# Four graph layers on eight cores: projections of all heads at once, stacked by DMA

## The chip, the cores and the metric

The kernel runs on the eight cores of one Trainium2 chip. Each core takes one of the eight graphs of the batch and runs the same program; no core talks to another. The time is that of the device in microseconds, of the slowest core. A core has the engines PE (TensorE), DVE (VectorE), ACT (ScalarE), POOL (GpSimd) and SP (SyncE, which here only issues DMAs), a memory of 128 partitions (SBUF) and eight banks of 128 x 512 float32 into which PE writes (PSUM).

## What is computed

A graph has 1024 nodes of 128 features and a mask adj (1024 x 1024). Four layers follow each other, each with `x = layernorm(x + layer(x, adj))`. Layer 0 and layer 1 are attention with four heads of 32 features, and only they are touched:

```python
# layer 0: keys in chunks of 128; softmax within each chunk, contexts summed over the eight chunks
scores = clip(q @ k.T / sqrt(32), -10, 10); scores = where(mask == 0, -10, scores)
attn = softmax(scores, over the 128 keys of a chunk)
ctx = sum over chunks of attn @ v
out = layernorm(ctx @ Wo.T + bo + x) * gamma + beta
# layer 1: softmax over all 1024 keys
scores = where(adj == 0, -inf, q @ k.T / sqrt(32)); attn = softmax(scores)
out = (attn @ v) @ wo.T + bo
```

with `q = x @ Wq.T + bq` and so on for k and v. Layers 2 and 3 are graph attention with additive scores.

## The kernel before

The program is written engine by engine; each engine works through its own queue in order, and semaphores tie the queues together. Nodes are cut into two halves c (512 each, `cut(c)`) and eight blocks of 128. Stage s of a name like xT(s, c) is the layer whose input it is.

**Precision by stacks.** Scores are products of float32r operands; to keep precision each operand is split into a high part and a low part (the rest). ACT makes the high part from PSUM with its bias (`pair_high`, `head_high`), DVE the low part (`pair_low`, `head_low`). In layer 0 the keys of a head are stacked, high over low, on 64 rows (k0), so that two heads (a pair) fill 128 rows; queries are repeated on 64 rows, high in qs[:, g], low in qs[:, 2 + g]. The projections therefore use weights in which each head's columns are repeated (`wide0`), and there are eight of them, PAIR_STEPS (half, q or k, pair). In layer 1 a head's stack has three times 32 rows (STACK1): queries high, high, low against keys high, low, high. PE projects each head three times, into three groups of rows of one bank (`project_head`, sixteen of them: HEAD_STEPS), and the copies land on the right rows at once. The last four, queries of half 1, are spread through layer 1's loop (LATE1 = 4, 6, 8, 12).

**Layer 0's loop.** Sixteen steps n (QUADS): half c = n // 8 of the queries against key block j = n % 8, four heads. Per step:
- PE: `pair(n, g)`, g = 0, 1: four matmuls each, 64 rows x 512 columns, into banks 2g and 2g + 1; `contexts0(n)` into bank 4 or 5 (alternating), `sums0(n)` into bank 6. In a turn of PE's loop: pair(n+1, 0), contexts0(n-1), pair(n+1, 1), sums0(n-1).
- DVE: `clip(n, g)` (L1364, clip and mask of two heads, 128 x 1024), `normalise0(n-3)` (L1378), in the first half the block's mask `mask0` (L1356).
- ACT: `reciprocal0(n-2)` (logarithm of the sums, L653, and exponential of its negative, L656), two `exp0` (L646).
- POOL: adds the normalised chunks up (L502), and loads adj_n.

Projections and values that are due later stand in the loop at steps LATE0 and VALUES0_AT; the first half's residual, norms and output projection (`contract(1, 0)`, `add_x`, `statistics`, `centred`, `scaled`, `norm`) stand at steps 11 to 14, with roots by POOL.

**Between the layers.** PE: project(1, 0) (values), project_head 0 to 7 of half 0, in between contract(1, 1); DVE: the low parts, between them residual and norms of half 1, then eight masks of layer 1 (mask_n, L1443); then turn_x(1, 1), xT(1, 1), project_head 8, 9, `scores1(0)`, 10, 11. POOL, once all clips are done, reloads mask_t (eight DMAs, L520), then waits for each mask of layer 1 and makes from it the mask of the maxima of layers 2 and 3 (L523), then mask_t anew (L526), its diagonals (L529, L533), and then `power(2, "", 0)`, the reciprocal root of the norm of stage 2, half 0 (L491, L494).

**Layer 1's loop.** Thirty-two units n (query block n // 4, head n % 4): PE `scores1(n+1)` (L982), transposes `turn1(n-2)` (L992), contexts of earlier units (L1002); DVE `maxima1(n)` (L1453) and half of the copies (L1460); ACT exponential (L711) and the other half (L688). At n = 24 and 25 (TURN2 - 2, TURN2 - 1) DVE does residual and norm of stage 2, half 0 (L1335 is the norm).

## Time and profile before

| | us |
|---|---|
| median of 3 runs | 360.76 (360.37 to 361.02) |
| the profiled execution | 361.76 |
| its span, slowest core (2) | 360.0 |
| spans of the eight cores | 354.7 to 360.0 |
| mean granted clock of PE, cores | 0.922 to 0.935 |
| busy: PE, DVE, ACT, POOL | 297.0, 277.9, 220.2, 122.8 |

The span is counted from the first to the last instruction of the slowest core; the remaining 1.8 us of the profiled execution lie around it. Times of rows are from the span's start. A row of a timeline has start, length, engine, line, operation, what is written from what, shapes, the number of instructions that were merged, and in brackets the idle time before it and what ended it. A float32 matmul has two records, a float32r one (the score products) one. "PEclk" is the share of full speed (2.4 GHz) that was granted: 0.5 is the low level, 1.2 GHz, and a value between is a mean over a stretch with both.

### The profile page before, as it was taken

The numbers are of one execution on the slowest core, as the hardware profiler recorded it, in microseconds if no ns is written. First come the engines' busy times: TensorE is split into PE (matmuls) and PEld (weight loads), VectorE is DVE, ScalarE is ACT, GpSimd is POOL, SyncE is SP. The second block draws the span as 40 slices with busy tenths as digits, with TensorE's granted clock in tenths as the row PEclk, the third lists the DMA queues.
The fourth block names the chain that finished last, engine by engine and source line by source line (L and its number), as shares of the span: only waits on it lengthen the run. The fifth ranks groups of instructions, "written<-read, shape, count | busy, mean of one in ns | idle before, by whom it ended". The sixth has DMA issues, their size and how long they took to land.

```text
span 360.0 us, 5893 instructions; the slowest of 8 cores (354.7 to 360.0 us)
## 1 busy us (share of the span) xinstructions
PE 297.0 (83%) x2062; PEld 152.4 (42%) x2062; DVE 277.9 (77%) x637; ACT 220.2 (61%) x359; POOL 122.8 (34%) x121
## 2 busy tenths in 40 slices
PE   3779999868827799999899669995888789899950
PEld 1323223313211557777677536993432222333320
DVE  3887999994895689999984856268928988877656
ACT  2447888866525488887584217643196678788521
POOL 2820454634629999999110001000000900001100
PEclk9969999989967999999999658999599999999995
DMA  5870345100580000000000000000024030100001
GB/s 111 136 141 10 58 64 92 24 0 3 83 150 0 0 3 2 3 2 2 0 2 3 2 0 1 2 0 5 2 53 125 1 119 1 58 2 0 1 0 58
DMA packets 10994, 11.87 MB, mean 33 GB/s; under 512 B 4403, under 2 KB 6963, under 8 KB 10966
## 3 DMA queue, kind: packets, MB, share of 16 engines
q0 software_dynamic: 3456, 6.29, 11.1%
q1 hardware_dynamic: 7078, 5.01, 5.2%
q10 hardware_dynamic: 432, 0.20, 0.3%
q8 instruction: 16, 0.26, 0.3%
q14 instruction: 12, 0.10, 0.1%
HBM read 17.19 MB, written 0.59 MB: 49 GB/s over the span
## 4 chain that ended last, share of the span: by engine, by line
PE 58%; DVE 20%; issue 10%; ACT 7%; DMA 3%; DVEq 0%; ACTq 0%; SPq 0%
PE ps L992 7%; PE ps L982 5%; PE ps L893 5%; PE ps L1124 5%; PE ps L1002 4%; PE ps L1113 4%; PE ps L903 4%; PE ps L911 3%; PE ps L872 3%; PE ps L1078 3%; PE ps L1093 3%; DVE vf L1290 2%; DVE arena L1364 2%; DVE bns L1313 2%; PE ps L824 2%
## 5 line engine op out<-in xcount | busy, mean ns | idle before, releaser
L742 ACT ACTIVATE arena<-mask_n,cols 128x512 f32<-128x512 f32 x38 | 27.2, 721 | 25.4 <-DVE mask_n L1539 25.4
L1453 DVE CUSTOM_DVE_ANT_0 arena<-ps,mask_n 128x1024 f32<-128x1024 f32 x32 | 39.0, 1217 | 3.4 <-PE ps L982 3.2
L711 ACT ACTIVATE arena<-arena,shmx 128x1024 f32<-128x1024 f32 x32 | 36.8, 1148 | 6.5 <-DVE shmx L1453 5.8
L1364 DVE SCALAR_TENSOR_TENSOR arena<-ps,mask_t 128x1024 f32<-128x1024 f32 x32 | 38.2, 1214 | 0.4 <-PE ps L893 0.3
L1078 PE MATMUL ps<-mask_t,ident_b 128*128 128x512 bf16 x80 | 31.4, 393 | 8.5 <-ACT ps L729 8.5
L646 ACT ACTIVATE arena<-arena 128x1024 f32<-128x1024 f32 x32 | 32.3, 1046 | 6.5 <-DVE arena L1364 6.4
L992 PE MATMUL ps<-ident,arena 128*128 128x128 f32 x256 | 33.7, 274 | 0.3 <-ACT arena L688 0.3
L1124 PE MATMUL ps<-arena,v 128*33 128x512 f32 x128 | 33.5, 604 | 0.0
L523 POOL TENSOR_SCALAR adj_n<-adj_n 128x1024 bf16<-128x1024 bf16 x8 | 29.4, 3673 | 10.1 <-DVE mask_n L1443 9.5
L1290 DVE CUSTOM_DVE_ANT_0 vf<-qs,adj_n 128x1024 bf16<-128x1024 f32 x24 | 29.1, 1224 | 4.0 <-DMA qs<-row_d 3.0
L992 PEld LDWEIGHTS ps<-ident,arena 128*128 128x128 f32 x256 | 29.2, 140 | 5.9 <-issue 2.1
L502 POOL TENSOR_TENSOR cT<-cT,arena 128x512 f32<-128x512 f32 x14 | 17.9, 1275 | 39.7 <-DVE arena L1378 39.7
L893 PE MATMUL ps<-qs,k 64*128 64x512 f32 x128 | 25.1, 472 | 7.1 <-DVE arena L1364 4.9
L526 POOL TENSOR_SCALAR mask_t<-mask_t 128x1024 bf16<-128x1024 bf16 x8 | 29.0, 3630 | 0.6
L982 PE MATMUL ps<-ks,qs 96*128 96x512 f32 x64 | 23.7, 452 | 5.4 <-DVE ks L1245 3.3
L742 ACT ACTIVATE arena<-ps,cols 128x512 f32<-128x512 f32 x42 | 27.9, 668 | 0.0
L1093 PE MATMUL ps<-rowst,sel 128*128 128x512 f32 x48 | 27.4, 599 | 0.0
L1460 DVE COPY arena<-ps 128x512 f32<-128x512 f32 x32 | 22.0, 688 | 6.8 <-PE ps L992 6.6
L688 ACT ACTIVATE arena<-ps 128x512 f32<-128x512 f32 x32 | 19.0, 595 | 12.5 <-PE ps L992 12.2
L1539 DVE SCALAR_TENSOR_TENSOR mask_n<-ks,cols,ps 128x512 f32<-128x512 f32 x25 | 18.3, 744 | 10.5 <-PE ps L1093 7.0
L1078 PEld LDWEIGHTS ps<-mask_t,ident_b 128*128 128x128 bf16 x80 | 8.3, 104 | 39.2 <-ACT ps L729 16.0
L893 PEld LDWEIGHTS ps<-qs,k 64*128 64x128 f32 x128 | 10.3, 198 | 32.5 <-DVE arena L1364 18.7
(156 smaller groups left out, 589.1 us busy)
## 6 DMA issues: line engine op xcount, KB each, us to landing
mask_t<-in_adj_t POOLq DMA_DIRECT2D x16, 256.0 KB, 7.9
adj_n<-in_adj_n POOLq DMA_DIRECT2D x8, 256.0 KB, 3.6
qs<-row_d SPq DMA_DIRECT2D x3, 512.0 KB, 6.1
ks<-row_d SPq DMA_DIRECT2D x3, 512.0 KB, 4.2
x<-in_x SPq DMA_DIRECT2D x2, 256.0 KB, 5.5
out<-x SPq DMA_DIRECT2D x2, 256.0 KB, 2.2
wts<-in_wts SPq DMA_DIRECT2D x1, 448.0 KB, 3.3
qs<-nshift SPq DMA_DIRECT2D x16, 0.5 KB, 2.0
```

The lines of the kernel that those rows point to most:

```text
L646: act.activation(prob0[:, n % 3, 2 * g:2 * g + 2, :], arg0[:, (2 * n + g) % 3, :, :], ACT.Exp, scale=2.0 * CLIP).then_inc(s_exp0, 1)
L711: act.activation(prob1[:, n % RING1, :], prob1[:, n % RING1, :], ACT.Exp, scale=-1.0, bias=shmx[:, n % 4:n % 4 + 1], accum_out=den[:, n:n ...
L742: act.activation(prob[:, r, :], src, ACT.Exp, bias=bias).then_inc(s_exp[layer], 1)
L893: mm = pe.matmul(ps[:, 2 * g + r, :], k0[rows, g, j * P:(j + 1) * P], qs[rows, 2 * low + g, cut(c)], start=low == 0, stop=low == 1)
L982: mm = pe.matmul(ps[:, 2 * (n % 2) + k, :], qs[0:3 * D, h, i * P:(i + 1) * P], ks[0:3 * D, h, cut(k)], start=True, stop=True)
L992: mm = pe.transpose(ps[:, 4 + k, m * P:(m + 1) * P], prob1[:, n % RING1, j * P:(j + 1) * P], ident[:, :])
L1078: pe.matmul(bank, ident_b[:, :], mask_t[:, j, cut(c)], start=opens, stop=False, skip_group_check=True)
L1093: pe.matmul(ps[:, r, :], sel[:, :], rows_of[layer][n][:, cut(c)], start=False, stop=True, skip_group_check=True).then_inc(s_score[layer], 1)
L1124: pe.matmul(ps[ODD * k:ODD * k + W3, 6 + c, :], v3[:, n, j + k, :], prob[:, (s + k) % DEEP, :], start=j == 0, stop=j == BLOCKS - 2, skip_g ...
L1290: dve.tensor_tensor_reduce(junk[:, maxima[layer][0] % 2, 0:terms.shape[1]], terms, mask, 1.0, LOWEST, ALU.add, ALU.max, accum_out=to).then ...
L1364: dve.scalar_tensor_tensor(arg0[:, (2 * n + g) % 3, :, :], ps[:, 2 * g:2 * g + 2, :], -0.5, mask_t[:, j, cut(c)].unsqueeze(1).to_broadcast ...
L1453: dve.tensor_tensor_reduce(prob1[:, n % RING1, :], pf[:, 2 * (n % 2) * HALF:(2 * (n % 2) + 2) * HALF], mask_n[:, i, :], 1.0, -LEAST, ALU.a ...
```

## The change

**Layer 0.** Projections are four instead of eight, STEPS0 (half, q or k), of all four heads at once with the plain weights. Keys' high and low parts lie in k0[:, 0] and k0[:, 1], queries' in qs[:, 2] and qs[:, 3], head h on rows 32h to 32h + 31. Scores are three products (PRODUCTS0: high by high, high by low, low by high) of four heads each, on 32 rows, in four row groups (`scores0`), into three slots of two banks that are used in turn (`slot0`); sums go to bank 7, contexts to bank 6. PE's turn is now scores0(n+1), sums0(n-1), contexts0(n-1); a context waits for the normalise before it. DVE normalises n-2 instead of n-3, behind both clips. Whatever needs a bank beside these takes bank 7 and waits for the logarithm before (`s_log`): project(0, 1), project_step(3), the weights' product, contract(1, 0), turn_x(1, 0). The last chunk of half 1 is not added up by POOL; contract(1, 1) takes it as a second operand. The masks of layer 1 move from behind the norms into DVE's steps 15 and 16 (seven of eight) and the eighth before the last norm.

**Layer 1.** The sixteen project_head become four project_flat (FLAT1: half and k or q), all heads at once, one matmul of 128 x 128 by 512 each; ACT and DVE split the result into high and low in a buffer of two places (flat). SP then copies every head's 32 rows to their three places in ks or qs, each copy one DMA of 32 partitions x 2 KB (64 KB), twelve for each flat. The keys of half 1 are copied head by head with a semaphore for each head (s_headed), so that scores1 of head 0 starts when its three copies have landed. POOL's reload of mask_t waits for the copies of half 0's keys and queries, on top of the clips. project(1, 1) stands ahead of scores1(0), and flat 3 (queries of half 1) at n = 4 of the loop.

```diff
-LATE1 = (4, 6, 8, 12)
+FLAT1 = ((0, "k"), (0, "q"), (1, "k"), (1, "q"))
+LATE1 = 4
-LATE0 = {1: 4, 2: 5, 4: 6, 5: 7}
-VALUES0_AT = 3
+STEPS0 = ((0, "k"), (0, "q"), (1, "k"), (1, "q"))
+PRODUCTS0 = ((0, 0), (0, 1), (1, 0))
+SLOTS0 = 3
+LATE0 = {1: 2, 3: 3}
+VALUES0_AT = 2
+WEIGHTS_AT = BLOCKS + 1
+CONTRACT_AT = BLOCKS + 3
+FOLD_AT = IB
+MASKS_AT = {QUADS - 1: (0, 4), QUADS: (4, 7)}
+TURN_AT = BLOCKS + 7
...
+            for f, (c, name) in enumerate(FLAT1):
+                to = ks if name == "k" else qs
+                if (c, name) == (1, "k"):
+                    sp.wait_ge(s_flat_hi, f + 1)
+                    for h in range(H):
+                        for r, low in ((0, 0), (2, 0), (1, 1)):
+                            if h == 0 and low:
+                                sp.wait_ge(s_flat_lo, f + 1)
+                            sp.dma_start(ks[D * r:D * r + D, h, cut(1)].bitcast(F32),
+                                         flat[D * h:D * h + D, f % 2, low, :].bitcast(F32)).then_inc(s_headed[h], 16)
+                    continue
+                for low in range(2):
+                    sp.wait_ge((s_flat_lo if low else s_flat_hi), f + 1)
+                    for h in range(H):
+                        for r, stack in enumerate(STACK1):
+                            if stack["qk".index(name)] == low:
+                                sp.dma_start(to[D * r:D * r + D, h, cut(c)].bitcast(F32),
+                                             flat[D * h:D * h + D, f % 2, low, :].bitcast(F32)).then_inc(s_stacked[f], 16)
...
             pool.wait_ge(s_clip, 2 * QUADS)
+            pool.wait_ge(s_stacked[1], 16 * H * len(STACK1))
             for j in range(BLOCKS):
                 pool.dma_start(mask_t[:, j, :], t["adj_t"][j * P:(j + 1) * P, :]).then_inc(s_at_again, 16)
...
+            def flat_high(f):
+                act.wait_ge(s_flat_ps, f + 1)
+                if f == 2:
+                    act.wait_ge(s_stacked[0], 16 * H * len(STACK1))
+                if f == 3:
+                    act.wait_ge(s_stacked[1], 16 * H * len(STACK1))
+                act.activation(flat[:, f % 2, 0, :], ps[:, flat_bank(f), :], ACT.Identity,
+                               bias=bcol[:, 2 + (FLAT1[f][1] == "k"), 0:1]).then_inc(s_flat_hi, 1)
...
+                need(pe, s_clip, 2 * n - 1)
+                for low_k, low_q in PRODUCTS0:
+                    for h in range(H):
+                        rows = slice(D * h, D * h + D)
+                        mm = pe.matmul(ps[:, 2 * slot0(n, h // 2) + h % 2, :], k0[rows, low_k, j * P:(j + 1) * P],
+                                       qs[rows, 2 + low_q, cut(c)], start=(low_k, low_q) == PRODUCTS0[0],
+                                       stop=(low_k, low_q) == PRODUCTS0[-1])
+                mm.then_inc(s_score0, 1)
...
             pe.wait_ge(s_clip, 2 * QUADS)
-            for e in range(3):
-                project_head(e)
+            for f in range(2):
+                project_flat(f)
             contract(1, 1)
-            for e in range(3, 8):
-                project_head(e)
             turn_x(1, 1)
 
             pe.wait_ge(s_ev["v"], ev("v", 1, 0))
-            project_head(8)
-            project_head(9)
+            project_flat(2)
+            project(1, 1)
...
-                if i in (0, IB):
-                    pe.wait_ge(s_head_lo, head_at(1, "q" if i else "k", h) + 1)
+                if i == 0:
+                    pe.wait_ge(s_headed[h], 16 * len(STACK1))
+                if n == 0:
+                    for f in range(2):
+                        pe.wait_ge(s_stacked[f], 16 * H * len(STACK1))
+                if n == H * IB:
+                    pe.wait_ge(s_stacked[3], 16 * H * len(STACK1))
```

## Rows read from the trace of the kernel before

**Rows 1.** The chain that ended last, by engine, from the page
```profile
PE 58%; DVE 20%; issue 10%; ACT 7%; DMA 3%; DVEq 0%; ACTq 0%; SPq 0%
```

**Rows 2.** Timeline of PE in layer 0; columns as told above
```profile
59.70 0.73 PE L893 MATMUL ps<-qs,k 64*128 64x512 f32 x4
...
60.37 1.06 PE L903 MATMUL ps<-arena,vf 128*32 128x512 f32 x8
...
63.02 0.73 PE L893 MATMUL ps<-qs,k 64*128 64x512 f32 x4
```

**Rows 3.** Timeline of ACT and DVE, layer 0, one step
```profile
49.18 0.60 ACT L653 ACTIVATE arena<-ps 128x512 f32<-128x512 f32 x1 [0.33 <-PE ps L911]
...
50.35 1.99 ACT L646 ACTIVATE arena<-arena 128x1024 f32<-128x1024 f32 x2
...
50.48 0.69 DVE L1378 TENSOR_TENSOR arena<-ps,arena 128x512 f32<-128x512 f32 x1 [0.29 <-ACT arena L656]
...
51.09 2.35 DVE L1364 SCALAR_TENSOR_TENSOR arena<-ps,mask_t 128x1024 f32<-128x1024 f32 x2
```

**Rows 4.** Timeline of DVE, norm chain of half 1 and masks of layer 1
```profile
93.53 0.69 DVE L1324 TENSOR_TENSOR w<-ps,x 128x512 f32<-128x512 f32 x1 [0.53 <-PE ps L805]
...
96.76 0.74 DVE L1245 SCALAR_TENSOR_TENSOR ks<-ps,bcol,ks 32x512 fp32r<-32x512 f32 x1
...
105.07 3.61 DVE L1443 TENSOR_SCALAR mask_n<-adj_n 128x1024 bf16<-128x1024 bf16 x8
```

**Rows 5.** Timeline of DVE, first and fifth maximum of layer 1
```profile
111.93 1.22 DVE L1453 CUSTOM_DVE_ANT_0 arena<-ps,mask_n 128x1024 f32<-128x1024 f32 x1 [1.51 <-PE ps L982]
...
124.49 1.21 DVE L1453 CUSTOM_DVE_ANT_0 arena<-ps,mask_n 128x1024 f32<-128x1024 f32 x1
```

**Rows 6.** Timeline of POOL, masks and the root of stage 2
```profile
105.59 29.94 POOL L523 TENSOR_SCALAR adj_n<-adj_n 128x1024 bf16<-128x1024 bf16 x8 [9.51 <-DVE mask_n L1443]
...
167.18 3.13 POOL L533 TENSOR_TENSOR mask_t<-mask_t,anti 128x128 bf16<-128x128 bf16 x8
...
175.35 0.23 POOL L491 TENSOR_SCALAR rstd<-mv 128x4 f32<-128x4 f32 x1 [5.04 <-DVE mv L1316]
...
175.67 1.05 POOL L494 TENSOR_TENSOR rstd<-rstd,expo 128x4 f32<-128x4 f32 x1
```

**Rows 7.** Timeline of DVE, norm of stage 2, half 0
```profile
177.05 1.11 DVE L1335 TENSOR_SCALAR x<-w,mv,rstd 128x128 f32<-128x128 f32 x4
```

**Rows 8.** Timeline of PE and DVE, ramp of layer 0
```profile
6.96 5.19 PE L860 MATMUL ps<-xT,arena 128*128 128x512 f32 x8 [0.78 <-ACT xT L555]
...
9.91 1.52 DVE L1234 SCALAR_TENSOR_TENSOR k<-ps,bcol,k 32x512 fp32r<-32x512 f32 x2 [2.26 <-ACT k L562]
...
15.69 1.23 DVE L1364 SCALAR_TENSOR_TENSOR arena<-ps,mask_t 128x1024 f32<-128x1024 f32 x1
```

**Rows 9.** Windows: stretch, length, busy time of each engine, clock, DMA share, GB/s
```profile
20.00:30.00 10.00, 9.37 (x36) 2.65 (x40) 6.56 (x9) 5.08 (x9) 0.39 (x3) 0.66 0.46 110
...
105.00:125.00 20.00, 14.62 (x69) 6.47 (x69) 13.86 (x25) 9.16 (x15) 19.02 (x6) 0.81 0.06 11
```

**Rows 10.** Timeline of DVE, the last two clips of layer 0
```profile
80.86 2.46 DVE L1364 SCALAR_TENSOR_TENSOR arena<-ps,mask_t 128x1024 f32<-128x1024 f32 x2
```

**Rows 11.** Timeline of ACT, first head projection of layer 1
```profile
90.68 0.68 ACT L572 ACTIVATE ks<-ps,bcol 96x512 fp32r<-96x512 f32 x1 [0.99 <-PE ps L872]
```

**Rows 12.** Timeline of PE, projections of heads 0 and 1, half 1
```profile
106.98 3.63 PE L872 MATMUL ps<-xT,wts 128*32 128x512 f32 x12 [0.78 <-ACT xT L555]
```

**Rows 13.** Timeline of SP's DMA issues: two examples
```profile
24.10 0.43 SPq L415 DMA_DIRECT2D ga<-in_ga  x1
...
278.42 1.88 SPq L437 DMA_DIRECT2D qs<-nshift  x3
```

**Rows 14.** Tile nshift, transfers of 4-byte pieces: issue to landing, us
```profile
DMA to landing us min/median/max: 1.9/2.0/2.6
```

**Rows 15.** Windows, columns as in rows 9: the reload of mask_t
```profile
94.00:104.00 10.00, 4.12 (x30) 0.81 (x22) 9.56 (x32) 4.09 (x9) 2.08 (x4) 0.91 1.07 165
```

More of the change, by code:

```diff
@@ L805, in by_blocks @@
                     mm = pe.matmul(ps[:, bank, k * P:(k + 1) * P], lhs[:, it * P:(it + 1) * P], rhs,
-                                   start=bias is None, stop=True, skip_group_check=True)
+                                   start=bias is None, stop=rest is None, skip_group_check=True)
+                if rest is not None:
+                    pe.wait_ge(s_norm0, QUADS)
+                    for k in range(IB):
+                        mm = pe.matmul(ps[:, bank, k * P:(k + 1) * P], rest[:, k * P:(k + 1) * P], rhs,
+                                       start=False, stop=True, skip_group_check=True)
                 mm.then_inc(done, 1)
@@ L897, in contexts0, with sums0 @@
+            def sums0(n):
+                need(pe, s_log, n)
+                pe.wait_ge(s_exp0, 2 * n + 2)
+                for h in range(H):
+                    mm = pe.matmul(ps[D * h:D * h + D, 7, :], ones_f[:, :], prob0[:, n % 3, h, :],
+                                   start=True, stop=True, skip_group_check=True)
+                mm.then_inc(s_den0, 1)
             def contexts0(n):
-                pe.wait_ge(s_exp0, 2 * n + 2)
-                need(pe, s_norm0, n - 1)
+                need(pe, s_norm0, n)
@@ L1427, in _ @@
             values01(1, 0)
-            for e in range(2):
-                head_low(e)
+            for f in range(2):
+                flat_low(f)
             add_x(1, 1)
```

359 lines of the change are left out of this document (153 added, 206 removed).

## The prediction

> **What bounds the kernel now.** I first read where the chain that ended last lies: PE holds 58% of it, DVE 20% [rows 1]. Then the timeline of PE in layer 0. One step n of the sixteen (eight key blocks for each half of the queries) takes 63.02 − 59.70 = 3.32 us, and PE is never idle in it: two groups of four score products at 0.67, and 1.98 for contexts and sums [rows 2]. So PE sets layer 0's steady step. The next engines are close behind: ACT needs 1.17 (logarithm and its exponential) + 1.99 (two exponentials of scores), with small overlaps 3.1 us; DVE needs 0.61 + 2 × 1.13 = 2.87 [rows 3]. Behind layer 0 stands a different bound, a chain on DVE: the residual and the two layer norms of the second half (93.53 to 105.07), into which six low-part operations of head projections (0.74 each) are put, then the eight masks, 3.61 us [rows 4]. From there PE works at a low clock and in small projections, and layer 1's first five maxima stand 3.14 us apart on average (111.93 to 124.49) [rows 5]. Last I read POOL, which is on no chain now: it works without a gap from 105.59 to 167.18 + 3.13 = 170.31 on the masks of layers 2 and 3, then is idle for 5.04 us until the layer norm of stage 2, half 0, gives it a variance; its reciprocal root (to 176.72) is what DVE's norm at 177.05 needs [rows 6, 7]. That slack of 5.04 us is what decides this change.
>
> **The change, ramp of layer 0.** The first score products wait for projections. Eight records at L860 (four projections of pairs, two records each) take 5.19 us [rows 8]; now two projections of all heads do. DVE has four low parts (two of 1.52, two of 0.75) and the fold copies, and starts the first clip at 15.69 [rows 8]. Afterwards it has two of 0.75; the second can start when the second projection is out (about 10.2), its high part 0.7 and the mask are made: 11.3 to 12.0. Twelve score products follow, first clip at about 13.1: **−2.6 us**. The wide copies of weights that fall away on ACT and DVE, and the fold copies that move to step 4, lie beside other work: nothing. project(0, 0), now ahead of the first scores on PE, fits before DVE's second low part; if it did not, the first clip would move by up to 1.1, what such a product takes elsewhere.
>
> **Steps of layer 0.** A head's keys and queries take 32 rows, so a step has three products of four heads in four row groups, where it had four rounds of two heads in two row groups. Two rounds now take 0.67 [rows 2], of which 2 × 0.213 (512 columns at the full level, 2.4 GHz) is streaming and 0.24 filling and draining; three rounds in one go are then 0.24 + 3 × 0.213 = 0.88, against 1.34. The trace shows no product on 32 rows: its bounds are 0.67 (the two rounds of now) and 2.8 (twelve one after another at 0.213, and the filling). I take 0.88, since four column groups run at once in the contexts, sixteen records in 1.98 [rows 2]. Sums and contexts now follow each other in one shape of the array, 1.9 instead of 1.98. PE: 2.8 per step. Then ACT's 3.1 is the longest, so the plain step falls from 3.32 to 3.1, not to 2.8. I worked the three queues through in their new order, with the waits for the one bank of sums (7) and the one of contexts (6). The steps 0 to 7 come to 3.3, 3.7, 5.4, 5.3, 3.3, 3.3, 3.3 and 3.0: DVE has a mask in each of the first seven, and steps 2 and 3 are long because project(0, 1) and project_step(3) use bank 7 and so wait on PE for the logarithm before, which ACT makes behind both exponentials of the step before; scores, sums and contexts are queued behind that wait, and DVE's values and low part wait for the result. So step 8 starts 30.6 us after the first clip, plus 1.7 for a low clock of PE in the ramp (granted 0.66 of full speed on average from 20 to 30 us [rows 9]): 45.4, where it started at 51.09 [rows 3]. In the second half DVE has what it had, except that it waits for contract(1, 0) in the middle of step 11 (1.1 us), and ACT's 3.1 replaces PE's 3.32 in the plain steps: 3.1, 4.2, 3.1, 4.6, 5.4, 5.3, 4.0 and 2.2 are 31.9, with 1.0 for low clock 32.9, against 83.32 − 51.09 = 32.2. Last clip done: 45.4 + 32.9 = 78.3, where it was 80.86 + 2.46 = 83.32 [rows 10]: **−5.0 us** in all.
>
> **From the last clip to the first flat projection.** Before, 90.68 − 83.32 = 7.4 us to the first high part of a head [rows 11]. After: exponential, sums, contexts (which wait for a normalise behind four masks on DVE), project(1, 0), project_flat(0): 6.8. So the first flat high part starts at 85.1. The masks of layer 1 fill DVE's idle time there and cost nothing as long as that cover stands; uncovered they would be the 3.61 of [rows 4].
>
> **The norm chain and layer 1's start.** DVE's chain of 11.5 us loses six low parts of 0.74, with their issue some 0.77 [rows 4], and gains two ahead of it; xn(1, 1) is due at about 95.0. Then turn 1.13, xT 0.6, one flat projection at low clock 2.1 (two heads took 3.63 [rows 12]), high and low part 1.5, and now a transfer: three DMAs on SP and a landing of 2.0 [rows 13, 14], with 0.5 for POOL's mask loads beside them. The first maximum stands at 104.8, where it was 111.93 [rows 5]: −7.1. Heads 1 to 3 arrive 1.4 to 2.4 us apart; four gaps of about 2.1 in place of 3.14 are −4. In the loop four head projections (0.85 on PE each) become one of 1.06: −2.3. flat_high(2) waits on ACT for the landing of the first twelve transfers (about 92.5), long past. **Uncapped, layer 1 would be 13.4 us ahead** by the norm at 177.05 [rows 7].
>
> **What is late next: POOL.** Its reload of mask_t, and by its order all its masks, now stands behind s_stacked[1], the landing of 24 DMAs that SP issues one after another: twelve for keys, twelve for queries of half 0. SP's nearest issues are 0.43 us long (128 rows) and 0.64 apart for transfers of 4-byte pieces (three in 1.88) [rows 13]; 24 × 64 KB at the 165 GB/s that the mask reload reached [rows 15] is 9.5 us, 0.40 each. I take 0.45 for transfers of 32 rows, between 0.30 and 0.64. The last is issued at 85.1 + 24 × 0.45 = 95.9 and lands at 97.9. POOL then issues eight loads, 4.2: 102.1. It no longer waits for DVE's masks; behind its new wait stand only its own mask work and the roots. Its work from the first mask to the last loop took 170.31 − 105.59 = 64.7 [rows 6]: done at 166.8, root 1.37 later at 168.2, where DVE, which is there from about 163.7, has waited 4.5 us; the norm stood at 177.05 [rows 7]. **−8.9 us.** What ACT and PE do ahead during that wait, some units of layer 1, is given back by a low clock of PE after it; I count both at nothing. Layers 2 and 3 are untouched.
>
> **A rule against the change.** SP's rows show issues 0.64 apart while each lands after 2.0 us, so transfers overlap [rows 13, 14]. The Trainium skill (DMA: Bandwidth & Descriptors, section Bandwidth) measures 0.95 us for one transfer of 64 KB. By that price without overlap the third rival would end at 363.9.
>
> **Sum.** The profiled execution took 361.76 us (span 360.0), 1.0 above the median of the runs. 361.76 − 8.9 = 352.9, against the median 360.76 − 8.9 = **351.8**.
>
> **Rivals.** (1) The gate opens early: transfers 0.30 apart would put POOL's root at 164.6, close to DVE's own 163.7, and the whole 13.4 comes: 347.4. For it: rows of 8 or 1 partitions issue faster than those of 128. Against it: 165 GB/s sets 0.40. Chance 0.12. (2) The products on 32 rows do not run four at once: at two at once they are 1.5 us, PE's step is 3.45, layer 0 gives only its ramp and some of the first half, POOL starts 3 to 4 us later: 355.5. For it: no row shows the shape. Against it: the four column groups. Chance 0.15. (3) Slower: of the 24 transfers only two overlap at a time, so that each takes half of the landing time, 2.0 / 2 = 1.0 us [rows 14]. POOL's root is then 24 × 0.55 = 13.2 us later, at 181.4 instead of 168.2, past the 177.05 of now by 4.4: 365.1. It decides from 0.45 + 8.9 / 24 = 0.82 us for a transfer on. For it: source and target both lie in SBUF, of which no row shows a transfer of this size, and four cores of a die do the same. Against it: the overlap in [rows 13, 14]. Chance 0.08. (4) Low clock: PE is idle in part of every step now, and if its clock falls for most of layer 0, PE's step is 5.6 and the gain is gone: 360 to 362. The rows show the low level, 1.2 of 2.4 GHz, for part of the ramp and behind 105 us, each time after PE had stood idle [rows 9], so 0.05. The forecast itself, POOL deciding with transfers between 0.35 and 0.64: 0.60.
>
> **How the numbers follow.** The forecast's own spread is 349 to 356. The range leaves out rival 3 and 4 and reaches to rival 1: 347 to 358. A measurement tells 0.2% (0.7 us) from no change. Faster: forecast, rivals 1 and 2, 0.87; the same 0.04 (between rivals 2 and 3, and 4); slower 0.09.
>
> **What would show it.** In the timeline of the changed kernel: L893's successor with twelve records in 0.88 us; the plain step of layer 0 at 3.1 with ACT without idle time; last clip done near 78; SP with 24 issues 0.45 apart from 85 on; POOL's first operation on adj_n at about 102 and no idle time before its root; DVE idle before the norm of stage 2, half 0, released by POOL, some 4 to 5 us. If that idle time is absent, the cap was not POOL's and the sum falls to rival 1 or 2; if the first mask is behind 111 us, rival 3 holds.

## The result and the profile after

The changed kernel takes **366.42 us** (median of 4 runs, 366.09 to 366.96) against 360.76 for the kernel before (median of 3): ratio 1.0157, 95% interval 1.0127 to 1.0188. It is **slower by 5.7 us** where 351.8 was forecast. Some executions of any kernel here come out longer, with the cores of one die at a lower clock (the kernel before once took 387.95); every median time here leaves them out. The profiled execution took 366.96 us, its span is 365.2 (core 4).

The chain that ended last, by engine, from the page of the changed kernel (before: [rows 1]); POOL and SP's queue had no share of it before:

```profile
PE 27%; POOL 19%; DVE 11%; issue 8%; ACT 4%; SPq 4%; DMA 3%; DVEq 0%; ACTq 0%; POOLq 0%
```

**Layer 0.** Timeline of PE and DVE, core 4 (start, length, engine, line, operation; idle time before it and its releaser in brackets): first PE in one step, then DVE in steps 4, 7 to 9, 11, 14 and 15:

```profile
25.85 0.98 PE L896 MATMUL ps<-qs,k 32*128 32x512 f32 x12
26.76 1.06 PE L906 MATMUL ps<-arena,ones_f 128*32 128x512 f32 x8
...
37.10 1.48 DVE L1427 COPY fold<-ident 33x33 f32<-33x33 f32 x2
...
49.19 1.21 DVE L1367 SCALAR_TENSOR_TENSOR arena<-ps,mask_t 128x1024 f32<-128x1024 f32 x1
50.32 0.67 DVE L1381 TENSOR_TENSOR arena<-ps,arena 128x512 f32<-128x512 f32 x1
50.92 1.21 DVE L1367 SCALAR_TENSOR_TENSOR arena<-ps,mask_t 128x1024 f32<-128x1024 f32 x1
...
54.92 1.71 DVE L1422 COPY aaw<-aa 128x128 f32<-128x128 f32 x4
...
63.53 0.69 DVE L1326 TENSOR_TENSOR w<-ps,x 128x512 f32<-128x512 f32 x1 [2.91 <-PE ps L816]
...
79.57 2.07 DVE L1337 TENSOR_SCALAR x<-w,mv,rstd 128x128 f32<-128x128 f32 x4
81.67 2.35 DVE L1367 SCALAR_TENSOR_TENSOR arena<-ps,mask_t 128x1024 f32<-128x1024 f32 x2
```

Twelve score products on 32 rows take 0.98, so four row groups do run at once. Around 50 us DVE goes from clip to normalise to clip without a gap, one plain step in 2.86. ACT has no gap there either and needs a little more, 48.72 − 45.68 = 3.04 a step:

```profile
45.68 0.58 ACT L669 ACTIVATE arena<-ps 128x512 f32<-128x512 f32 x1
...
48.72 0.58 ACT L669 ACTIVATE arena<-ps 128x512 f32<-128x512 f32 x1
...
54.44 1.06 ACT L662 ACTIVATE arena<-arena 128x1024 f32<-128x1024 f32 x1 [0.49 <-DVE arena L1367]
```

So ACT falls 0.2 behind DVE in such a step, but no more than two of them follow each other (7 and 8), and in the next long step of DVE ACT waits for it again (0.49): the length of the loop is DVE's. The last clip ends at 81.67 + 2.35 = 84.02 (before 83.32, [rows 10]).

**The stacking.** Timeline of SP's queue:

```profile
91.66 7.59 SPq L433 DMA_DIRECT2D ks<-flat  x12
99.29 7.56 SPq L433 DMA_DIRECT2D qs<-flat  x12
106.89 8.17 SPq L424 DMA_DIRECT2D ks<-flat  x12
```

From issue to landing, for the 36 transfers at L433 (all but half 1's keys):

```profile
DMA to landing us min/median/max: 1.9/2.0/2.7
```

The same for the twelve at L424, half 1's keys, head by head:

```profile
DMA to landing us min/median/max: 2.0/6.2/6.8
```

A transfer costs SP 7.59 / 12 = **0.63 us** (0.59 for the issue itself). Most land after 2.0 us; those at L424, which the first maxima wait for, after 6.2.

**Layer 1 and POOL.** Timeline of DVE:

```profile
111.23 1.22 DVE L1459 CUSTOM_DVE_ANT_0 arena<-ps,mask_n 128x1024 f32<-128x1024 f32 x1 [3.22 <-PE ps L999]
...
117.83 1.22 DVE L1459 CUSTOM_DVE_ANT_0 arena<-ps,mask_n 128x1024 f32<-128x1024 f32 x1 [5.37 <-PE ps L999]
...
126.15 1.22 DVE L1459 CUSTOM_DVE_ANT_0 arena<-ps,mask_n 128x1024 f32<-128x1024 f32 x1
...
178.98 1.11 DVE L1337 TENSOR_SCALAR x<-w,mv,rstd 128x128 f32<-128x128 f32 x4 [1.92 <-POOL rstd L512]
```

And of POOL:

```profile
108.84 4.36 POOL L539 DMA_DIRECT2D mask_t<-in_adj_t  x8 [19.73 <-DMA qs<-flat]
113.28 7.35 POOL L542 TENSOR_SCALAR adj_n<-adj_n 128x1024 bf16<-128x1024 bf16 x2
...
177.59 0.23 POOL L509 TENSOR_SCALAR rstd<-mv 128x4 f32<-128x4 f32 x1
177.90 1.04 POOL L512 TENSOR_TENSOR rstd<-rstd,expo 128x4 f32<-128x4 f32 x1
```

POOL stands 19.73 us at its gate, sends its reload at 108.84, just as SP's keys go out, starts its masks 7.7 us later than before (113.28, there 105.59 [rows 6]) and has no slack left: its root is at the end of the chain, and DVE waits 1.92 us for it. The second maximum waits 5.37 us, the fifth stands at 126.15 (124.49, [rows 5]). What follows the norm's wait runs at a lower clock (windows: length, busy time of each engine, granted clock, DMA share, GB/s):

```profile
174.00:180.00 6.00, 3.46 (x36) 2.53 (x34) 4.01 (x15) 2.59 (x5) 4.86 (x13) 1.00 0.00 0
180.00:185.00 5.00, 4.24 (x39) 3.09 (x39) 4.55 (x12) 3.02 (x5) 0.00 (x0) 0.73 0.00 0
```

The page shows the slowest core, before the change another one than after it, and each time one that had lost more than the median core by step 8 (3.1 us before, 2.2 after). So the landmarks below are medians over the eight cores of the start (or end) of the named instruction, in us; e1, e6, e7 and e10 are experiments told of below:

| landmark | before | changed | e1 | e6 | e7 | e10 |
|---|---|---|---|---|---|---|
| first clip | 15.7 | 13.0 | 13.3 | 13.2 | 13.2 | 13.1 |
| clip of step 8 | 48.3 | 45.6 | 46.0 | 45.8 | 45.4 | 44.4 |
| last clip, end | 80.4 | 80.4 | 81.1 | 80.5 | 80.5 | 77.3 |
| second norm of layer 1, end | 101.2 | 97.6 | 100.2 | 97.6 | 97.6 | 93.8 |
| maximum 0 | 107.8 | 107.8 | 109.3 | 108.0 | 107.6 | 103.5 |
| maximum 4 | 120.6 | 123.9 | 119.9 | 118.0 | 117.5 | 114.5 |
| POOL's first mask | 101.7 | 109.5 | 90.7 | 104.8 | 104.5 | 100.9 |
| maximum 24 | 167.6 | 167.6 | 164.2 | 162.4 | 161.9 | 159.4 |
| norm of stage 2, half 0 | 173.6 | 175.2 | 170.3 | 175.0 | 167.8 | 165.3 |
| maximum 31 | 185.5 | 188.8 | 182.1 | 188.8 | 179.8 | 177.3 |
| end | 357.3 | 361.4 | 353.9 | 361.5 | 352.4 | 349.1 |

Three things stand in the first two columns: layer 0 gives its ramp and loses it again by the last clip; the stacking loses 3.3 us against the kernel before between maxima 0 and 4, which the loop wins back by maximum 24 (fewer head projections); and from 24 to 31, where both do the same work, 18.0 us become 21.2.

### The profile page after: what moved, and what is told of

Same layout as the page of the kernel before. It is cut to its first block, busy times and chain, and to the rows that moved or that the text cites. A ratio compares the mean times of both kernels' runs of the same rounds, so it can differ in the third digit from the quotient of the medians.

```text
span 365.2 us, 5826 instructions; the slowest of 8 cores (360.2 to 365.2 us)
## 1 busy us (share of the span) xinstructions
PE 282.7 (77%) x2028; PEld 153.9 (42%) x2038; DVE 266.8 (73%) x617; ACT 210.4 (58%) x342; POOL 121.4 (33%) x120
## 3 DMA queue, kind: packets, MB, share of 16 engines
q0 software_dynamic: 3456, 6.29, 11.2%
## 4 chain that ended last, share of the span: by engine, by line
PE 27%; POOL 19%; DVE 11%; issue 8%; ACT 4%; SPq 4%; DMA 3%; DVEq 0%; ACTq 0%; POOLq 0%
POOL adj_n L542 8%; POOL mask_t L545 8%; PE ps L1134 5%; PE ps L1123 4%; SPq L433 4%; PE ps L1103 3%; PE ps L1088 3%; DVE vf L1292 3%; PE ps L1009 2%; PE ps L1019 2%; PE ps L1145 2%; DVE mask_n L1541 2%; ACT ps L740 2%; DVE x L1337 1%; PE ps L842 1%
## 5 line engine op out<-in xcount | busy, mean ns | idle before, releaser
L662 ACT ACTIVATE arena<-arena 128x1024 f32<-128x1024 f32 x32 | 33.4, 1052 | 17.2 <-DVE arena L1367 16.8
L999 PE MATMUL ps<-ks,qs 96*128 96x512 f32 x64 | 25.7, 486 | 14.6 <-DMA ks<-flat 8.9
L1009 PE MATMUL ps<-ident,arena 128*128 128x128 f32 x256 | 35.2, 282 | 0.3 <-ACT arena L699 0.3
L1134 PE MATMUL ps<-arena,v 128*33 128x512 f32 x128 | 34.3, 617 | 0.0
L1088 PE MATMUL ps<-mask_t,ident_b 128*128 128x512 bf16 x72 | 28.9, 401 | 6.8 <-ACT ps L740 6.8
L1009 PEld LDWEIGHTS ps<-ident,arena 128*128 128x128 f32 x256 | 30.6, 145 | 6.2 <-issue 2.4
L520 POOL TENSOR_TENSOR cT<-cT,arena 128x512 f32<-128x512 f32 x13 | 16.9, 1298 | 37.2 <-DVE arena L1381 37.2
L896 PE MATMUL ps<-qs,k 32*128 32x512 f32 x192 | 16.6, 449 | 10.3 <-DVE arena L1367 10.1
L563 POOL TENSOR_SCALAR arena<-vtot,alone 128x128 f32<-128x128 f32 x8 | 8.8, 1114 | 42.8 <-ACT vtot L625 42.8
```

The lines of the kernel that those rows point to most:

```text
L662: act.activation(prob0[:, n % 3, 2 * g:2 * g + 2, :], arg0[:, (2 * n + g) % 3, :, :], ACT.Exp, scale=2.0 * CLIP).then_inc(s_exp0, 1)
L1009: mm = pe.transpose(ps[:, 4 + k, m * P:(m + 1) * P], prob1[:, n % RING1, j * P:(j + 1) * P], ident[:, :])
L1088: pe.matmul(bank, ident_b[:, :], mask_t[:, j, cut(c)], start=opens, stop=False, skip_group_check=True)
L1134: pe.matmul(ps[ODD * k:ODD * k + W3, 6 + c, :], v3[:, n, j + k, :], prob[:, (s + k) % DEEP, :], start=j == 0, stop=j == BLOCKS - 2, skip_g ...
```

## The experiments

In every expectation A is my theory, as far as it bears on that run, and B and C are the rivals named there. Theory **A** as a whole: POOL's gate, the reload beside the keys and (from e9 on) DVE's extra work in steps that it bounds make the loss. **Rivals** as a whole: the denser layer 0 draws a lower clock; SP's own queue makes the keys late; POOL's masks slow DVE.

### POOL's gate, POOL's root, and the two halves of the change

**e1**, the gate taken away:

```diff
             pool.wait_ge(s_clip, 2 * QUADS)
-            pool.wait_ge(s_stacked[1], 16 * H * len(STACK1))
```

> The changed kernel without POOL's wait for the landed query transfers ahead of its reload of mask_t; nothing else differs. It touches three readings of the changed kernel's trace: POOL's mask chain starts at 109.5 us (median core) and so ends at 173.8, DVE's norm of layer 2 waits 1.9 us for POOL's root, and the keys of the second half land in 6.2 us because the reload is then under way. Theory A (POOL's gate makes the late part of the loss, SP's line of transfers the early part): the reload is out by 95, the keys land in 2 to 3 us, POOL starts its masks at about 86 to 94 and ends by 160, the norm waits for nothing; maximum 4 comes 2 to 3 us earlier (121 to 122), maximum 31 about 4 to 5 us earlier, total 361 to 363 against 366.4. Rival B (the gate is free, the loss is all in SP's line and in a lower clock): POOL moves but the total stays at 365 to 367. Rival C (POOL's masks now slow DVE's norm chain of the first layer, 85 to 100 us, through the port they share): the second norm of layer 1 ends 2 us later than 97.6 and the total stays above 364.

Measured: **357.42 us** (before 360.74; ratio 0.990, interval 0.988 to 0.992), 9.0 less than the changed kernel: one wait turned a gain into a loss. The fall is twice what A had said (361 to 363 in all), and B is out. Timeline of POOL (core 7):

```profile
87.48 4.51 POOL L538 DMA_DIRECT2D mask_t<-in_adj_t  x8
92.07 7.42 POOL L541 TENSOR_SCALAR adj_n<-adj_n 128x1024 bf16<-128x1024 bf16 x2
```

Timeline of DVE, the second norm of layer 1 and the norm of stage 2:

```profile
99.69 1.82 DVE L1336 TENSOR_SCALAR x<-w,mv,rstd 128x128 f32<-128x128 f32 x4
...
171.74 1.11 DVE L1336 TENSOR_SCALAR x<-w,mv,rstd 128x128 f32<-128x128 f32 x4
```

Landing of the keys, L424:

```profile
DMA to landing us min/median/max: 2.0/2.0/2.5
```

The reload is out long before the keys, which land after 2.0; the norm of stage 2 (171.74) waits for nobody. Rival C is there too: beside POOL's masks four norm instructions take 1.82 instead of 1.11, and the second norm of layer 1 comes 2.6 us later, of which 0.7 stands at the last clip already. It is paid, but it is the smaller sum.

**e2**, the root for the norm of stage 2 moved from the end of POOL's chain to ACT:

```diff
-            power(2, "", 0)
...
+                if n == TURN2 - 1:
+                    root(2, "", 0)
```

> The changed kernel with the root for the first norm of layer 2 computed by ACT inside the loop of layer 1 and no longer by POOL at the end of its mask chain; POOL's chain and SP's transfers stay as they are. Theory A: the 1.9 us wait of the norm goes, and with it the idle stretch in which the granted clock fell (180 to 190 us); maximum 31 comes 2.5 to 3.5 us earlier, total 363 to 364. Rival B (the wait is slack that something else takes up, say the end of POOL's masks on which the first scores of layer 2 wait, or ACT's own queue): total within 0.7 us of 366.4. ACT's two added instructions cost about 0.5 us on ACT, which is not the bound in the loop.

Measured: 364.22 us (ratio 1.0094, 1.0071 to 1.0118), 2.2 less, between the two. Maxima 24 to 31 take 169.99 to 187.93 = 17.9 us, as before, against 21.2: the wait of 1.9 and the low clock behind it are gone, 3.3 together. That profile stood 2.4 us later at maximum 24 than the changed kernel's, which an edit behind it can't do; so 2.2 is what the total shows, 3.3 what the stretch shows.

**e3 and e4**, each half of the change alone. e3 keeps project_head and its 16 steps for layer 1, e4 keeps the pairs of layer 0:

> Layer 0 of the change alone: its direct products of 32 rows, the banks, the masks ahead of the loop and POOL's last addition taken out, but the keys and queries of layer 1 projected per head as before, with no stacking transfers and no gate for POOL. Theory A (layer 0's part is a gain of the 3.6 us seen at the second norm of layer 1, the stacking is the loss): maximum 0 at 105 or earlier against 107.8 before, maximum 4 at 116 to 117 against 120.6, total 356 to 358 against 360.9. Rival B (the denser layer 0 costs granted clock in everything after it, 0.88 to 0.90 as a mean against 0.92 to 0.94 before, and that is where the 5.6 us went): mean clock near 0.90 here too, total 361 to 365.

> Layer 1's part of the change alone: layer 0 as before, keys and queries projected once for all heads and stacked by the 48 transfers of SP, POOL gated as in the change, the masks of layer 1 between the norm and the loop as before. Theory A (the stacking is the loss): maximum 4 at 126 to 128 against 120.6 before, POOL's chain ends at 175 or later, total 368 to 371 against 360.9. Rival B (the loss is layer 0's clock): total 360 to 363. That the two parts add: the change's +5.6 us is the sum of this one's and of the kernel with layer 0 alone within 1.5 us.

Measured: e3 366.54 us (1.0144, 1.0114 to 1.0173), e4 364.41 us (1.0092, 1.0068 to 1.0116). **Both halves lose**, and A missed on both, as did B. The clock is no explanation of e3: it is 0.913 to 0.926 on its cores, nearly that of before. e3's loss stands in one place, between last clip and second norm (25.5 us against 20.8 before). There DVE (core 4) works beside POOL's masks, which nothing held:

```profile
98.93 1.86 DVE L1354 SCALAR_TENSOR_TENSOR w<-w,rstd,vf 128x128 f32<-128x128 f32 x4
100.82 0.87 DVE L1317 BATCH_NORM_STATS2 bns<-w 128x6 f32<-128x128 f32 x4
...
104.82 2.53 DVE L1339 TENSOR_SCALAR x<-w,mv,rstd 128x128 f32<-128x128 f32 x4
```

Four of these took 1.1 where POOL was still ([rows 7] for L1335, the same operation as L1339). The two rows explain 0.7 + 1.4 of the 4.7 us. So e3 measured POOL's early masks as well as layer 0; e8 mends that. e4 showed what I hadn't seen: with layer 0 as before its second norm ends at 96.9 (median), against 101.2 before and 97.6 in the changed kernel. The 3.6 us that the changed kernel has there are layer 1's own, head operations that left DVE's chain; layer 0 contributes none. The halves do not add (3.7 and 5.8 against 5.7).

### The reload beside the keys, and POOL as the end of the chain

**e5**, e1 with POOL's masks held until mask_n is written; **e6**, the changed kernel with its gate, the reload sent behind POOL's fourth mask; **e7**, e6 with e2's root; **e8**, e3 with e5's wait.

The edit of e5 and e8, then that of e6 and e7 (the same eight DMAs are taken from ahead of the loop):

```diff
+            pool.wait_ge(s_mask1, BLOCKS)
             for j in range(BLOCKS):
                 pool.wait_ge(s_mask1, j + 1)
```

```diff
             for j in range(BLOCKS):
+                if j == IB:
+                    for k in range(BLOCKS):
+                        pool.dma_start(mask_t[:, k, :], t["adj_t"][k * P:(k + 1) * P, :]).then_inc(s_at_again, 16)
                 pool.wait_ge(s_mask1, j + 1)
```

> The kernel without POOL's gate (357.4 us) with one wait added: POOL still sends its reload of mask_t at once, but starts its masks only when DVE has written all eight blocks of mask_n, the last of them just ahead of the second norm of layer 1. In the ungated kernel POOL started at 90.7 us and DVE's norm took 477 ns per instruction where it otherwise takes 340. Theory A (POOL's masks beside DVE's norm chain cost that chain the 2.6 us by which the second norm moved, 100.2 against 97.6): norm ends at 97.5 to 98, maximum 0 at 106.5 to 107.5, POOL's chain from 97.5 to 162, early enough for the norm of layer 2 at 167; total 355 to 356. Rival B (the norm chain was late for another reason, or what is won there is lost on SP's transfers): total within 0.7 us of 357.4.

> The changed kernel with its gate, and the eight DMAs of the reload of mask_t moved behind the first four of POOL's masks on adj_n, some 15 us later, past the keys' transfers. Theory A (two separate costs: the reload's 2 MB beside the keys' transfers make them land in 6.2 us instead of 2.0, and POOL's late chain holds the norm of layer 2): the keys land in 2 to 2.5 us, maximum 1 comes at 111.5 (115.2), maximum 4 at 120 to 121 (123.9), but POOL's chain still ends at 173 to 174, so the norm of layer 2 waits 4 to 5 us for it instead of 1.9 and the total stays at 365 to 366.5. Rival B (the landing of 6.2 us comes of SP's own queue, twelve transfers in flight): the landing stays above 5 us, maximum 4 at 123 to 124. Rival C (the norm's wait is slack): total 362 to 363.

> As the kernel with the late reload, and the root for the first norm of layer 2 on ACT inside the loop. Theory A: both costs are gone; maximum 4 at 120 to 121, no wait of the norm, units 24 to 31 in 18.0 us, total 360.5 to 361.5, which is where the kernel before stands. If POOL's masks, which end at 174, hold the first scores of layer 2, the total is above 363.

> The kernel with layer 0 of the change alone (366.5 us), with POOL's masks held until all of mask_n is written. There the second norm of layer 1 ended at 106.1, 25.5 us behind the last clip, against 20.8 us in the kernel before, and DVE's norm took 897 ns per instruction against 340, beside POOL's masks from 90 us on. Theory A (that is all of its loss): norm ends at 101 to 102, maximum 0 at 108 to 109, total 360 to 361.5, so layer 0's part of the change is worth nothing either way. Rival B (layer 0's new form costs by itself, in clock or in the tail behind the last clip): total 363 to 366.

| run | us | ratio, 95% interval |
|---|---|---|
| e5 | 358.28 | 0.9942, 0.9918 to 0.9967 |
| e6 | 364.70 | 1.0121, 1.0088 to 1.0153 |
| e7 | 357.19 | 0.9907, 0.9880 to 0.9934 |
| e8 | 364.67 | 1.0124, 1.0089 to 1.0159 |

e6 is the run that tells the two costs apart. Landing of the keys, L424, core 6:

```profile
DMA to landing us min/median/max: 2.0/2.0/2.0
```

Timeline of DVE, maxima 0 and 1 and the norm of stage 2:

```profile
109.15 1.22 DVE L1460 CUSTOM_DVE_ANT_0 arena<-ps,mask_n 128x1024 f32<-128x1024 f32 x1 [3.47 <-PE ps L1000]
...
111.09 1.22 DVE L1460 CUSTOM_DVE_ANT_0 arena<-ps,mask_n 128x1024 f32<-128x1024 f32 x1 [0.71 <-PE ps L1000]
...
176.29 1.11 DVE L1338 TENSOR_SCALAR x<-w,mv,rstd 128x128 f32<-128x128 f32 x4 [5.63 <-POOL rstd L512]
```

The window behind that wait, columns as above:

```profile
176.00:181.00 5.00, 3.39 (x12) 2.69 (x13) 4.29 (x10) 1.40 (x3) 0.26 (x1) 0.50 0.00 0
```

Without the reload beside them the keys land after 2.0, the maxima follow each other 1.9 apart, and maximum 4 comes 5.9 us earlier (118.0 against 123.9). At the norm nearly all of it is given back: DVE waits 5.63 instead of 1.92, and PE comes out of the wait at 0.50 of full clock, 1.2 GHz. Maximum 31 stands at 188.8 in both; the total gained 1.7. B (SP's own queue) and C are out; A held in kind, not in every size: the maxima come 2 us earlier than it had said (118.0 against 120 to 121 for the fifth), the norm's wait and the total are about a us off. e7 takes the wait away as well: maxima 24 to 31 in 17.9 us and 357.2 in all, 3.3 us better than A had said (360.5 to 361.5), 9.2 better than the changed kernel. **So the reload and the root together are worth 9.2, by themselves 1.7 and 2.2**: each hides behind the other.

e5 shows that this way of holding POOL's masks is worth nothing (B): the norm comes 1.5 us earlier than in e1, maximum 0 at the same 109.3, with the median transfer at L433 landing after 5.7, as most of them now meet the reload. But the hold ends just ahead of the norm: in e5's trace (core 7) POOL starts at 97.89, the norm at 97.94, and its four instructions still take 1.84. e8 (B again): the second norm ends at 104.4, not 101 to 102, and the total falls by 1.9 of the 5.8, so layer 0's part costs about 4 us where layer 1 is as before, with POOL held back too.

### What DVE does in layer 0

The steps from clip to clip, medians over the cores (us); e14 is the changed kernel with six copies moved (told below), and agrees with e10 to 0.01 in steps 4 and 9:

| step | 0 | 1 | 2 | 3 | 4 | 5 | 6 | 7 | 8 | 9 | 10 | 11 | 12 | 13 | 14 |
|---|---|---|---|---|---|---|---|---|---|---|---|---|---|---|---|
| before | 3.34 | 4.71 | 5.11 | 3.79 | 4.22 | 4.38 | 3.38 | 3.24 | 3.47 | 3.80 | 3.38 | 3.32 | 6.44 | 5.35 | 4.01 |
| forecast | 3.3 | 3.7 | 5.4 | 5.3 | 3.3 | 3.3 | 3.3 | 3.0 | 3.1 | 4.2 | 3.1 | 4.6 | 5.4 | 5.3 | 4.0 |
| changed | 3.71 | 3.58 | 5.37 | 5.42 | 4.89 | 3.21 | 3.39 | 2.86 | 2.86 | 5.63 | 2.86 | 4.95 | 5.34 | 5.35 | 4.97 |
| e14 | 3.43 | 3.58 | 5.37 | 5.42 | 3.38 | 3.38 | 3.38 | 2.86 | 2.86 | 3.99 | 2.86 | 5.08 | 5.34 | 5.35 | 4.97 |

**e9**, e7 with the eight masks of layer 1 written behind the second norm, as before; **e10**, e9 with the four copies into aaw and the two into fold moved to just ahead of layer 1's loop; **e11**, the changed kernel with e9's edit alone; **e12**, e4 with e7's edits, so that e7 less e12 is layer 0's part. The masks' edit:

```diff
-                if n in MASKS_AT:
-                    mask1(*MASKS_AT[n])
...
-            mask1(7, 8)
             norm(1, X[1], 1, "xn", 1)
+            mask1(0, BLOCKS)
```

The copies' edit, of e10 and e14, shown where they are put (the same lines leave layer 0's steps 9 and 4):

```diff
             flat_low(2)
             values01(1, 1)
+            dve.wait_ge(s_fill, 5)
+            for k in range(2):
+                for kind in range(2):
+                    at = HEADS[2 + k] * kind
+                    dve.tensor_copy(aaw[:, k, kind, :], aa[:, k, at:at + 1].to_broadcast([P, P])).then_inc(s_aaw, 1)
...
+            for at in (0, ODD):
+                dve.tensor_copy(fold[at:at + W3, :], ident[at:at + W3, at:at + W3]).then_inc(s_fold, 1)
```

> As the kernel with the late reload and ACT's root (357.2 us), and the eight masks of layer 1 (L1386 of the changed kernel) taken out of layer 0's last two steps and out of the tail, and written as in the kernel before, behind the second norm of layer 1. Behind this stand the steps from clip to clip, medians over the cores: a plain step of the changed kernel takes 2.86 us and DVE is busy all through it, a plain step of the kernel before took 3.3 to 3.4 with DVE idle in between; step 14, with four masks in it, takes 4.97 where it took 4.01. Theory A (in a step that DVE bounds, each added instruction of DVE costs its whole time, so that the masks are not hidden as the forecast had them): last clip 2.0 to 2.6 us earlier (78.0 to 78.5 against 80.5), second norm 4 to 4.5 us earlier (93.2 to 93.6 against 97.6), the masks then lie in the 10 us between norm and first maximum, maximum 0 at 103.5 to 104.5; total 352.5 to 354. Rival B (DVE waits in those steps anyway, the masks filled the wait): last clip at 80 or later, maximum 0 within 1 us of 107.6, total 356.5 to 358.

> As the kernel with the masks back behind the norm, and DVE's four copies into aaw (step 9) and its two into fold (step 4) moved out of layer 0 to just ahead of the loop of layer 1, where DVE waits 3 us for the first scores. Step 9 takes 5.63 us against 3.80 in the kernel before, step 4 takes 4.90 against 4.22, where a plain step takes 2.86 to 3.4. Theory A (as above, DVE bounds the steps): step 9 falls by 1.5 to 1.9 us, step 4 by 1.3 to 1.7, every later point of the chain comes 3 us earlier, total 349.5 to 351. Rival B (step 9 is long for its weights and the one bank they share with the sums, step 4 for the projected keys): less than 1 us of it comes, total within 1 us of the kernel with the masks back.

> The changed kernel with nothing but the eight masks moved back behind the second norm of layer 1. Theory A: the second norm comes 4 to 4.5 us earlier (93.3 against 97.6); SP's line of transfers starts with the last clip, only 2.0 to 2.6 us earlier, so POOL's gate and the end of its chain move by that much alone: maximum 0 at 104.5 to 105.5, POOL's first mask at 107, the norm of layer 2 at 172.7 to 173.2, total 363.5 to 364.5 against 366.4. Rival B (no gain of the masks in layer 0): 366 to 367.

> Layer 0 as before, layer 1's part of the change (364.4 us alone), with the late reload and ACT's root. Against the kernel that differs only in having layer 0 of the change too (357.2 us) it gives what layer 0's part is worth where POOL holds nothing up. Theory A (its part is worth nothing as it was made: last clip at 79.9 there and 80.5 here, second norm 96.9 and 97.6): total 356 to 357.5, the same or up to 1 us faster. Rival B (layer 0's part is a gain that POOL's gate had hidden): 359.5 or more.

| run | us | ratio, 95% interval |
|---|---|---|
| e9 | 357.75 | 0.9912, 0.9882 to 0.9942 |
| e10 | 353.64 (three runs) | 0.9779, 0.9730 to 0.9829 |
| e11 | 366.09 | 1.0141, 1.0089 to 1.0193 |
| e12 | 357.11 | 0.9893, 0.9858 to 0.9927 |

e9 and e11: **A fell** for the masks. The last clip stands at 80.6 in e9, and step 14 is as long as it was: those masks lie behind the last clips, not in the step I had blamed, and DVE has idle time there and behind the norm. They cost nothing in either place.

e10: A held for the copies, though its total (349.5 to 351) counted the masks' gain too and so was missed by 2.6. Step 9 falls from 5.63 to 3.99, step 4 from 4.90 to 3.38, and everything behind comes 3 to 3.7 us earlier; 4.1 in all against e9. It **beats both kernels**, by 7.3 us the one before and by 12.8 the changed one. DVE in step 9 and ahead of the loop, core 2:

```profile
51.71 1.22 DVE L1369 SCALAR_TENSOR_TENSOR arena<-ps,mask_t 128x1024 f32<-128x1024 f32 x1
52.84 0.68 DVE L1383 TENSOR_TENSOR arena<-ps,arena 128x512 f32<-128x512 f32 x1
53.44 2.35 DVE L1369 SCALAR_TENSOR_TENSOR arena<-ps,mask_t 128x1024 f32<-128x1024 f32 x2
...
102.72 0.62 DVE L1444 COPY aaw<-aa 128x128 f32<-128x128 f32 x4
```

The same four copies take 0.62 there and 1.71 in the changed kernel's step 9, where POOL adds a chunk at 55.09. One of the four, by itself, stands until that addition has ended:

```profile
55.18 1.31 DVE L1422 COPY aaw<-aa 128x128 f32<-128x128 f32 x1
...
55.09 1.31 POOL L520 TENSOR_TENSOR cT<-cT,arena 128x512 f32<-128x512 f32 x1 [2.21 <-DVE arena L1381]
```

The second fold copy in step 4 (37.29, 1.29 beside an addition from 37.26) and the second norm instruction in step 14 (79.82, 1.30 beside one from 79.73) stand in the same way. The order of the change makes these meet: DVE's extra work now lies right behind the normalise, whose end releases POOL's addition, where the aaw copies and the norm lay ahead of the normalise before. So of the 1.6 us that the aaw copies cost in step 9 some 1.1 are this wait, and of the 1.5 of the fold copies about 1.1 too. A rival to moving the copies out of layer 0 was not run: to put them ahead of the normalise, in the same steps.

e12: 357.1 against 357.2. With the reload late and the root on ACT, layer 0's part of the change, as it was made, is worth **nothing**.

**e13**, e8 with e9's edit; **e14**, the changed kernel with the copies moved and nothing else:

> Layer 0 of the change with layer 1 projected per head (364.7 us), and the eight masks of layer 1 moved back behind the second norm. With the masks in the tail the norm ended 23.4 us behind the last clip, against 20.8 in the kernel before; there DVE has nine subtractions of the heads in the same stretch. Theory A (the masks are what the tail of this form lost: 3 us of DVE's time in a stretch that DVE fills): the tail takes 20.5 to 21 us, second norm at 101.5, maximum 0 at 108 to 108.5, total 361 to 362. Rival B (the tail is longer for what PE does there, its added products into the one bank and the heads at the low clock): tail 23 us, total 364 to 366.

> The changed kernel (366.4 us) with nothing but DVE's four copies into aaw and two into fold moved from layer 0's steps 9 and 4 to just ahead of the loop of layer 1. Theory A (DVE bounds those steps, so all later points come earlier by the whole of it, SP's transfers and POOL's gate with them): last clip at 77.3, maximum 0 at 104.6, the norm of layer 2 at 172, total 362.7 to 363.7. Rival B (the gate of POOL or the norm's wait takes it back): total above 365.

Measured: e13 362.81 us (1.0072, 1.0040 to 1.0104), the tail from last clip to norm 22.1 us, between the theories' 21 and 23. The masks are some 1.9 us of e8's loss, in a tail in which DVE also has the heads' subtractions; the other 2 are open. e14 **360.96 us** (1.0012, 0.9994 to 1.0029): moving six small copies wins 5.5 us and brings the changed kernel level with the kernel before. That is 2 us more than A had said. In its trace maximum 4 comes 3.7 earlier, as the last clip does (77.0), but maximum 31 only 3.6. The remainder of the total's 5.5 lies in the slowest core: over all executions the span of the median core falls from 361.3 to 357.4, 3.9 us, and that of the slowest from 3.7 to 2.0 us above it. Why the cores lie closer together is open.

## Why the prediction was wrong, step by step

The forecast was faster, 351.8; it is slower, 366.4, beyond the range. In its order:

**Ramp: right.** First clip 15.7 to 13.0 (median), 2.7 against 2.6.

**Products on 32 rows: right.** A group of twelve takes 0.98, and 0.91 until the next instruction, where 0.88 was taken; rival 2 is out.

**Steps of layer 0: wrong, twice.** The last clip, forecast done at 78.3, came at 84.0 on the slowest core and 80.4 as the median, no gain at all. First, the base: the steps 0 to 7 were forecast at 32.3 with low clock and took 32.7, but the gain was counted against the 35.4 of the slowest core (15.69 to 51.09), of which about 3 us were that core's own; the median core took 32.3 before and had nothing to give. Second, "ACT's 3.1 is the longest" misled: ACT does need 3.04, but DVE sets the pace, at 2.86 in a plain step, and all that DVE has beyond its two clips and normalise is added in full. The fold copies "that move to step 4 lie beside other work: nothing" cost 1.5, step 9 took 1.4 more than forecast, with its aaw copies slowed from 0.64 to 1.71 beside POOL's addition, and step 14 took 1.0 more for the norm, for the same reason by its row (2.07 for four instructions against 1.11). e10 and e14 showed the copies; the norm in step 14 was not tried. Together the second half took 34.8 where 32.9 was forecast. That the first half came within 0.4 of its forecast is luck: without the 1.7 added for a low clock its steps were put at 30.6, and 1.6 of what they took beyond that is step 4.

**Masks of layer 1 at nothing: right** for the changed kernel (e9, e11), not where layer 1 is projected per head (e13).

**Norm chain: the chain was right, its start was not.** From last clip to norm 17.1 us (median) against 95.0 − 78.3 = 16.7.

**POOL's gate: the mechanism right, its start 11 us too early.** The first mask was forecast at 102.1 and came at 113.28: SP started at 91.66 instead of 85.1 (6.6, of which 5.7 is the late last clip), 24 transfers took 15.2 instead of 10.8 (0.63 each, at the end of the 0.30 to 0.64 that I had bounded: 4.4), the loads 0.2 more: 11.2. POOL's work after that took 64.3 against 64.7. So DVE did wait for POOL's root, but 1.92 and not 4.5, as DVE was late too, and its norm stood at 178.98 and not at 168.2; that is 1.9 later than the 177.05 of before. Rival 3's sign, a first mask behind 111 us, is there, but not its cause of 1.0 a transfer. It decided from 0.82 us alone; it needed only 0.63 together with a last clip that gained nothing. I had varied one term of that sum at a time.

**The landing of the keys: wrong.** It was put at 2.0, "with 0.5 for POOL's mask loads beside them", and was 6.2. The gate that held POOL opened with the queries' landing, and so sent 2 MB of reload into the very transfers that PE was waiting for. e6: 5.9 us at maximum 4.

**The low clock behind the wait for POOL's root, of which the forecast said "I count both at nothing" (the clock and the work done ahead): wrong.** The wait costs its length and the clock after it: 3.3 us for a wait of 1.9 (e2's stretch of maxima 24 to 31).

Of the 14.6 us between forecast and result, e7 accounts for 9.2 (reload and root), e10 against e9 for 4.1 (copies), e9 against e7 for −0.6 (within the spread of both), and 1.8 remain between e10's 353.6 and the forecast (all rounded). The order of those edits matters: the copies alone win 5.5.

## What to carry to other kernels

Ask of a gate not only when it opens but what it lets loose at that moment: a bulk load released by the landing of small transfers meets the next small ones. A chain with 5 us of slack on an idle engine is a bound in waiting; price every term of its start together, and take what is not its own work (here one root) off its end, as two late things hide each other and each alone shows little. When an edit takes the bound off PE, the next engine's small copies, free until then, cost their whole time, and more where a third engine's work that they now meet holds them: look at what each instruction releases before putting others right behind it.

## What the runs showed of the hardware

- Each issue of a 64 KB transfer of 32 rows from SBUF to SBUF takes SP 0.59 us, and the next follows 0.63 after it, in every kernel here that has such transfers; it lands after 2.0 us alone and after 5.1 to 6.9 beside POOL's reload of 2 MB (medians of twelve, as medians over the cores: the queries of half 0 in e5, those of half 1 in e6). Twelve in a row take 7.6 us, although the data of one is not waited for before the next goes out.
- Beside POOL's work some DVE instructions slow down: four copies into aaw from 0.62 to 1.71 us, four norm instructions from 1.11 to 2.53, four with a scalar and two tensors from 1.14 to 1.86. Others don't: bn_stats keeps its 0.87 for four, and the clips and maxima, which read PSUM and one mask, their 1.21 to 1.23. The Trainium skill (SBUF — State Buffer, section SBUF: two separate sides) says that DVE and GpSimd share a pair of ports under an exclusive lock, which DVE takes in a two-port mode or with two SBUF inputs, and that the one who starts first keeps it for its whole instruction. The first part fits the rows: the operation with two tensors (w, vf) has two SBUF inputs, bn_stats one; whether the copies and the norm ran in a two-port mode no run shows. The second part fits POOL's additions: the copy beside the one of 55.09 to 56.40 stands until 56.49. It does not fit POOL's masks: in e3 a mask runs from 98.82 for 3.63 us, the first of the four at L1354 stands until 100.00, and the other three take their usual 0.34 beside the same mask. There the measured rows decide.
- After waits of DVE of 1.92 and 5.63 us, around which PE was idle for 2.5 of 6 us (changed kernel, 174 to 180) and for 4.7 of 6.3 (e6, 170 to 176.3), PE's granted clock was 0.73 and 0.50 over the next 5 us, that is partly and wholly at 1.2 of 2.4 GHz.
- The mean granted clock ranks none of these kernels: before 0.922 to 0.935 on its cores, e1 0.901 to 0.910 and yet 3.3 us faster, changed 0.884 to 0.903.
